# Four chained transformer layers over four batches: the head of each batch moved into the tail of the preceding one

## The chip, the core and the metric

The kernel runs on one core of a Trainium2 chip. Its time is the device time of one execution in microseconds (us). The engines named here are PE (TensorE, the matrix engine), ACT (ScalarE), DVE (VectorE), POOL (GpSimd) and SP (SyncE, which issues every DMA of this kernel). PE accumulates into PSUM, which has eight banks of 128 x 512 float32 words; everything else lies in SBUF.

## The reference

For each of four batches four layers follow each other. Each attends from 512 tokens `x` (512 features), or from the context, to 512 or 1024 keys.

```python
x = L0(x, ctx)   # layer norm, 16 heads of 32, attention to ctx, output projection, residual, GELU MLP 512-2048-512
x = L1(x, ctx)   # 32 query heads on 8 key heads of 16, additive mask, output projection, residual, layer norm
x = L2(x, ctx)   # queries from x, keys and values from normalised ctx, gated residual
x = L3(ctx, x)   # queries from x, keys and values from ctx and x together (1024 keys), RMS norm, GELU MLP
```

All is float32. Layer 0, whose beginning the change concerns, is

```python
z = layer_norm(x);  q = z @ q_w + q_b;  k = ctx @ k_w + k_b;  v = ctx @ v_w + v_b
x = x + softmax(q k^T * scale) v @ cproj_w + cproj_b
x = x + gelu(layer_norm(x) @ fc_w + fc_b) @ proj_w + proj_b
```

## The kernel before

A hardware loop (L619) runs its body once per batch; the body is unrolled, some 2,500 PE rows long. Ahead of the loop one block of code loads the first batch's `ctx` and `x`, the first two weights and the constants. At the end of the body every engine passes a barrier, clears its semaphores, passes another, and branches back (L1345 to L1347).

**Two halves of every number.** Matmuls run on operands rounded to the PE's fast 32-bit format. To keep precision each operand is held as a high half (the rounded value) and a low half (what rounding lost), and a product is three matmuls: high by high, low by high, high by low (L787 to L795). So each 512 x 512 weight has to be **split** before use: ACT copies it to a high half (L1078), then DVE (L1199) or POOL (L758) subtracts to make the low half; `low_by_vector` (L86) says which of the two. Activations are split in the same way: ACT copies, DVE subtracts (L1203, L1223, L1224).

**The order** is written by hand: `layer_steps` (L109) gives one list of steps per layer, and each engine walks the joined list (`STEPS`, L205) and issues its own part of each step, in that order. An engine's queue is strictly in this order; a wait in it holds all that stands behind.

**The steps that matter here**, at the head of layer 0 (L138 to L142):
- `ctxT c`: PE transposes 128 columns of the context into a PSUM bank; ACT and DVE split it to `ctx_high`, `ctx_low`.
- `split v`, `split k`, `split q`: layer 0's first three weights. In this kernel POOL makes the low halves of k and q.
- `norm x`: statistics on DVE (L1152, L1153, L1173), one power on POOL (`rstd`, L747), scaling on DVE (L1179) to `zrow`, which is the tile `at`.
- `xT z c`: PE transposes `zrow`, ACT applies weight and bias (L1055), DVE splits to `x_high` and a low half.
- `v t`: a quarter of the values, drained by DVE (L1239). `q u`, `k u`: four heads' queries or keys each, u from 0 to 3. **A q or k step has a long tail**: ACT drains its bank to `q_full` or `k_full` (L1094) and copies the high half (L1098), POOL makes the low half (L752), and SP then issues three DMAs of 256 KB, the **stacking** (L702), that lay the halves out in `qs` or `ks` for scores. `q_full` and `q_high` exist once, and so do `k_full` and `k_high`: the drain of the next q waits until the former q's stacking has landed (L1085 to L1087), and so for k.
- `emax`, `max`, `maxT`: row maxima of scores ahead of the softmax; `score`: the scores that ACT turns to exponentials (L1104).

`in_parts` (L90) cuts the q, k and v steps into four parts, each of three matmuls, and from the 18th part on puts one `emax` behind each.

**The ring.** The products of all these steps go through two PSUM banks in turn: the i-th such step takes bank i mod 2, and PE may start it when the step two places earlier has been drained (`take_ring`, L781).

At the other end of the body stands layer 3's MLP (L190 to L201): `up f` and `down f` for f from 0 to 3 in the order up0, up1, down0, up2, down1, up3, down2, down3, then `mlp_out` on DVE (two operations per quarter of the tokens, L1341 and L1342). SP loads the next batch's `ctx` at down0, its `x` and the v weight when up3 is done (L718 to L731), the k weight when down2 is done; after the last matmul it issues a small copy (L733) and the four stores of the result (L736).

Of the kernel before, what the change touches and what calls it, by code (L numbers as in the profile page):

```python
# [32 lines left out]
P = 128  # L33
# [75 lines left out]
def layer_steps(L):  # L109
# [130 lines left out]
def build(nc, A, out):  # L240
# [10 lines left out]
    with ctx:  # L251
# [50 lines left out]
        m32, mtmp = pt[0:1, 0, 0, :].bitcast(I32), pt[0:1, 0, 1, :]  # L302
        krow = [pt[0:1, 1, i, :] for i in range(2)]
# [35 lines left out]
        next_in, x_free = sem("next_in"), sem("x_free")  # L339
        ctx_in, mask_in = sem("ctx_in"), sem("mask_in")  # L340
# [67 lines left out]
        def wait_stacked(eng, g):  # L408
# [4 lines left out]
            if n == 0:  # L413
                eng.wait_ge(krows_in, 16 * (UB + 2))
            elif n == 1:
# [88 lines left out]
        high_home = {(0, "v"): hid_low[:, 0], (0, "k"): hid_low[:, 1], (0, "q"): hid_high[:, 1], (0, "o"): hid_low[:, 0],  # L504
# [16 lines left out]
        def wait_source(eng, step):  # L521

            if in_whole(step):
# [94 lines left out]

        with nc.Fori(0, B) as b:  # L619
            block = nc.Block()  # L620
            with block:

                @block.sync
                def _(sp):
# [22 lines left out]
                    for step in STEPS:  # L647
# [25 lines left out]
                        elif kind in ("q", "k"):  # L673
# [44 lines left out]
                        elif kind == "down" and n == 3 and step[2] in (0, 2):  # L718
                            if step[2] == 0:
                                sp.wait_ge(norm_done, N_NORM[("norm", 3, "mid")])  # L720
                                sp.dma_start(cx, tokens(A["ctx_2048"], b + 1)).then_inc(next_in, 16)
                            else:
                                wait_ring_full(sp, ("up", 3, NFB - 1, NC - 1))
                                sp.dma_start(xn, tokens(A["x"], b + 1)).then_inc(next_in, 16)
                        if step in LAST_USE:
# [3 lines left out]
                            elif i - len(WEIGHTS) < AHEAD:  # L729
                                wait_weights_used(sp, *WEIGHTS[i - WSLOTS])  # L730
                                sp.dma_start(weight_slot(i - len(WEIGHTS)), weight_source(i - len(WEIGHTS))).then_inc(next_in, 16)  # L731
                    sp.wait_ge(down_done, N_DOWN[("down", 3, NFB - 1)])
                    sp.dma_start(ks[96:99, 2].bitcast(F32), ks[96:99, 1].bitcast(F32)).then_inc(next_in, 16)  # L733
# [4 lines left out]
                    sp.wait_ge(next_in, 16 * (5 + AHEAD))  # L738
# [34 lines left out]
                def _(pe):  # L773
                    def need_weight(n, name):

                        if low_by_vector(n, name):
# [20 lines left out]
                    for whole in STEPS:  # L797
# [8 lines left out]
                        if kind in ("ctxT", "xT", "aT"):  # L806
                            if kind == "ctxT":
                                src, c = cx, step[1]
                            elif kind == "xT":
# [184 lines left out]
                        elif kind == "down":  # L994
                            f = step[2]
                            need_weight(n, f"down{f}")
                            pe.wait_ge(halves_done, N_HALVES[("up", n, f, NC - 1)])
# [3 lines left out]
                            for t in range(NT):  # L1001
# [8 lines left out]
                            last.then_inc(down_done, 1)  # L1010
# [3 lines left out]
                def _(act):  # L1014
                    for step in STEPS:
# [40 lines left out]
                        elif kind == "split":  # L1056
                            name = step[2]
                            if WINDEX[n, name] >= AHEAD:
                                act.wait_ge(*w_landed(n, name))

                            if name in MLP_ORDER[2:]:
# [3 lines left out]
                            elif (n, name) == (1, "k"):  # L1065
                                wait_weights_used(act, 0, "k")
# [66 lines left out]
                def _(dve):  # L1133
# [21 lines left out]
                    def norm(step):  # L1155
                        _, n, what = step
                        eps = LAYERS[n].eps
                        if what == "ctx":
                            dve.wait_ge(ctx_in, 16)
                        if what == "out":  # L1160
# [26 lines left out]
                    for step in STEPS:  # L1187
# [17 lines left out]
                        elif in_whole(step):  # L1205
# [11 lines left out]
                            elif n == 0 and step[2] == "z":  # L1217
                                high, low = x_high[:, step[3], :], x_lows[0][:, step[3], :]
                                if step[3] == 0:
                                    dve.wait_ge(krows_in, 16 * (UB + 2))  # L1220
# [198 lines left out]
```

## Time and profile before

| | |
|---|---|
| median of 3 runs | 3979.01 us (3972.64 to 3999.62) |
| profiled execution | 3976.22 us, span of its trace 3974.4 us, mean granted PE clock 0.938 |
| busy, share of the span | PE 3409.1 us (86%), DVE 1950.8 (49%), ACT 1447.2 (36%), POOL 596.8 (15%) |
| DMA | 279.52 MB, 34.2% of 16 engines on SP's queue |

A granted clock of 1.00 is 2.4 GHz, 0.50 is 1.2 GHz. A timeline row begins with the start and the duration in us, then engine, source line, operation, output<-input and count; in square brackets stands how long the engine had been idle and who ended that. "SPq" rows are the issue of a DMA, not its transfer. A row of windows holds the stretch, its length, the busy us of PE, PEld (weight loads), DVE, ACT and POOL with the number of instructions, the granted clock, the busy share of the DMA engines and GB/s.

### The profile page before, as it was taken

How to read it: one execution, taken by the hardware profiler on the slowest of the kernel's cores; microseconds unless marked ns; L12 is line 12 of the kernel's file. 1: busy time of each engine (PE TensorE's matmuls, PEld its weight loads, DVE VectorE, ACT ScalarE, POOL GpSimd, SP SyncE). 2: the span in 40 equal slices, each digit the busy share in tenths (PEclk: the TensorE clock that was granted, in tenths of full speed). 3: DMA queues.
4: the chain of work that ended last, by engine and by line, in shares of the span. 5: the costliest groups of instructions: out<-in, count | busy, mean ns of one | idle time of the engine just before them, and what ended most of it. 6: DMA issues, size and time to landing. Idle time of an engine off the chain costs nothing. (4 is left out here: it accounts for less than half of the span.)

```text
span 3974.4 us, 45118 instructions
## 1 busy us (share of the span) xinstructions
PE 3409.1 (86%) x16256; PEld 2225.0 (56%) x16256; DVE 1950.8 (49%) x3360; ACT 1447.2 (36%) x1600; POOL 596.8 (15%) x296
## 2 busy tenths in 40 slices
PE   4898988899689898889968989888996998978989
PEld 3475554537547555453744755545474575554537
DVE  3555544545355554354445555535444545553644
ACT  2432334253143233525224323343422433434342
POOL 4110022110111002211011100321102110022110
PEclk9998999999799899999989999999997999999999
DMA  5342233612434224361343331535035232153513
GB/s 115 53 132 38 33 65 64 97 28 88 93 51 132 38 33 69 63 94 28 103 88 57 117 49 23 83 62 88 20 110 95 64 102 42 23 98 54 81 30 109
DMA packets 156081, 279.52 MB, mean 70 GB/s; under 512 B 15896, under 2 KB 22812, under 8 KB 155824
## 3 DMA queue, kind: packets, MB, share of 16 engines
q1 hardware_dynamic: 155860, 276.48, 34.2%
q8 instruction: 150, 2.46, 0.3%
q14 instruction: 71, 0.58, 0.0%
HBM read 160.82 MB, written 4.19 MB: 42 GB/s over the span
## 5 line engine op out<-in xcount | busy, mean ns | idle before, releaser
L1104 ACT ACTIVATE pt<-score_banks 128x1024 f32<-128x1024 f32 x768 | 759.6, 1022 | 833.9 <-PE score_banks L928 463.1
L1270 DVE TENSOR_REDUCE mcol<-bank 128x1 f32<-128x512 f32 x512 | 348.2, 689 | 330.7 <-PE bank L896 326.0
L924 PE MATMUL score_banks<-qs,ks 99*128 99x512 f32 (+1 forms) x1280 | 425.6, 410 | 22.9 <-ACT pt L1104 19.9
L1267 DVE CUSTOM_DVE_ANT_0 bank<-bank,wide 128x512 f32<-128x512 f32 x416 | 284.6, 708 | 238.6 <-PE bank L896 238.0
L896 PE MATMUL bank<-ks,qs 97*128 97x512 f32 (+1 forms) x768 | 325.4, 440 | 71.2 <-DVE mcol L1270 40.5
L1253 DVE TENSOR_REDUCE mcol<-score_banks 128x2 f32<-128x1024 f32 x256 | 301.1, 1222 | 171.6 <-PE score_banks L887 171.1
L924 PEld LDWEIGHTS score_banks<-qs,ks 99*128 99x128 f32 (+1 forms) x1280 | 236.3, 191 | 155.5 <-ACT pt L1104 80.1
L896 PEld LDWEIGHTS bank<-ks,qs 97*128 97x128 f32 (+1 forms) x768 | 145.2, 191 | 305.1 <-issue 257.0
L769 POOL TENSOR_TENSOR at<-at,rden 128x512 f32<-128x512 f32 x64 | 95.8, 1497 | 1352.5 <-DVE rden L1312 1352.5
L965 PE MATMUL bank<-pt,v 128*32 128x512 f32 x2048 | 281.8, 623 | 0.0
L967 PE MATMUL bank<-pt,ones 128*32 128x512 f32 x2048 | 275.1, 609 | 0.0
L1295 DVE STREAM_TRANSPOSE denT<-bank 128x512 f32<-128x512 f32 x80 | 57.3, 716 | 358.3 <-PE bank L967 263.2
L990 PE MATMUL bank<-x_high,w_high 128*128 128x512 f32 x512 | 202.7, 396 | 3.9 <-ACT rden L1055 3.1
L928 PE MATMUL score_banks<-ks,ident_r 128*128 128x512 f32 x512 | 205.2, 401 | 0.0
L927 PE MATMUL score_banks<-ks,ident_r 128*128 128x512 f32 x512 | 204.5, 399 | 0.0
L1199 DVE TENSOR_TENSOR w_low<-w,w_high 128x2048 fp32r<-128x2048 f32 x60 | 137.5, 2292 | 130.4 <-ACT w_high L1078 130.4
L991 PE MATMUL bank<-x_high,w_low 128*128 128x512 f32 x512 | 200.9, 392 | 0.0
L992 PE MATMUL bank<-x_low,w_high 128*128 128x512 f32 x512 | 200.5, 392 | 0.0
L1006 PE MATMUL score_banks<-w_low,hid_high 128*128 128x512 f32 x512 | 199.3, 389 | 0.0
L1005 PE MATMUL score_banks<-w_high,hid_low 128*128 128x512 f32 x512 | 199.3, 389 | 0.0
L1004 PE MATMUL score_banks<-w_high,hid_high 128*128 128x512 f32 x512 | 199.3, 389 | 0.0
L887 PE MATMUL score_banks<-ks,qs 97*128 97x512 f32 x512 | 172.3, 419 | 19.4 <-issue 9.7
(209 smaller groups left out, 5893.2 us busy)
## 6 DMA issues: line engine op xcount, KB each, us to landing
ks<-k_high SPq DMA_DIRECT2D x136, 256.0 KB, 5.7
w<-in_up SPq DMA_DIRECT2D x32, 1024.0 KB, 5.0
w<-in_down SPq DMA_DIRECT2D x32, 1024.0 KB, 5.4
qs<-q_high SPq DMA_DIRECT2D x112, 256.0 KB, 7.0
ks<-k_full SPq DMA_DIRECT2D x72, 256.0 KB, 7.1
w<-in_v SPq DMA_DIRECT2D x17, 1024.0 KB, 5.4
w<-in_q SPq DMA_DIRECT2D x16, 1024.0 KB, 5.7
qs<-q_full SPq DMA_DIRECT2D x64, 256.0 KB, 6.9
```

The lines of the kernel that those rows point to most:

```text
L896: nc.tensor.matmul(o[:, :], q_of(g)[0:L.row + 1, j, t * P:(t + 1) * P], k_of(g, h, kh)[0:L.row + 1, :], start=True, stop=True).then_inc(ri ...
L924: last = nc.tensor.matmul(o, k_of(g, kt // NT, kh)[0:L.row + 3, kt % NT * P:(kt % NT + 1) * P], q_of(g)[0:L.row + 3, j, :], start=True, st ...
L927: nc.tensor.matmul(o, ident_r[:, :], maskT[:, 0, kt, :], start=False, stop=False)
L928: last = nc.tensor.matmul(o, ident_r[:, :], maskT[:, 1, kt, :], start=False, stop=True)
L965: nc.tensor.matmul(num[rows, :], v_at(n, kt)[:, f0:f0 + 32], p_, start=kt == 0, stop=kt == L.kt - 1)
L967: last = nc.tensor.matmul(den[rows, :], ones[:, :], p_, start=kt == 0, stop=kt == L.kt - 1)
L990: nc.tensor.matmul(o[:, :], high[:, c, cols], x_high[:, c, :], start=(c == 0), stop=False)
L991: nc.tensor.matmul(o[:, :], low[:, c, cols], x_high[:, c, :], start=False, stop=False)
L1104: nc.scalar.activation(pt[:, i % PTB], score_banks[:, 2 * (i % 2):2 * (i % 2) + 2, :], ACT.Exp, scale=L.scale).then_inc(exp_done, 1)
L1253: nc.vector.tensor_reduce(mcol[:, g % 2, h, 4 * j + t:4 * j + t + 2], early_bank(e), AX.X, ALU.max).then_inc(emax_done, 1)
L1267: nc.vector.tensor_tensor_reduce(bank[:, :], bank[:, :], wide[:, 0, t, :], 1.0, LOWEST, ALU.add, ALU.max, col).then_inc(free_of(step), 1)
L1270: ins = nc.vector.tensor_reduce(col, bank[:, :], AX.X, ALU.max)
```

## The change

The loop is turned. The steps `ctxT`, `norm x`, `split v`, `split k` and `xT z` of a batch leave the head of its own body and stand in the last MLP of the body before: `ctxT` behind up3's predecessor up2, the rest around down3, whose quarters (`part`) are issued in two groups with `xT z` between. What the first batch needs is done by six new blocks of code ahead of the loop, one engine's result being handed to the next by the barrier between blocks; the last batch prepares a batch that never runs. To make room, k's high half lies in `qs[:, 3]`, so `k 3` now precedes `q 3` and SP restores one row of `qs` behind it; the low half of q is DVE's; the key-mask rows lie in `wide`; the small copy at the end is issued when down2 is done. The lone counter of the next batch's loads becomes one per load.

```diff
+BEFORE_BATCH = ((0, "v"), (0, "k"))
 def low_by_vector(n, name):
-    return (n, name) == (0, "v") or (name in MLP_ORDER and (n, name) != (3, "up0"))
+    return (n, name) in ((0, "v"), (0, "q")) or (name in MLP_ORDER and (n, name) != (3, "up0"))
...
-        steps = [("ctxT", c) for c in range(NC)] + [split(0, "v"), split(0, "k"), split(0, "q")]
-        steps += [("norm", 0, "x"), v(0), v(1), k(0)] + [("xT", 0, "z", c) for c in range(NC)]
-        steps += in_parts([q(0), k(1), q(1), v(2), v(3), q(2), k(2), q(3), k(3)], early(done), 17)
+        steps = [split(0, "q"), v(0), v(1), k(0)]
+        steps += in_parts([q(0), k(1), q(1), v(2), v(3), q(2), k(2), k(3), q(3)], early(done), 17)
...
         for i, name in enumerate(MLP_ORDER):
             f = int(name[-1])
+            if (n, name) == (3, f"down{NFB - 1}"):
+                steps += [("norm", 0, "x"), split(0, "v")]
+                steps += [("part", ("down", n, f), t) for t in range(2)]
+                steps += [("xT", 0, "z", c) for c in range(NC)] + [split(0, "k")]
+                steps.append(("part", ("down", n, f), 2))
             steps += [("up", n, f, m) for m in range(NC)] if name[:2] == "up" else [("down", n, f)]
+            if (n, name) == (3, "up2"):
+                steps += [("ctxT", c) for c in range(NC)]
...
+        with nc.Block() as block:
+            @block.tensor      # 16 transposes of ctx
+            @block.scalar      # high halves of the v and k weights
+            @block.vector      # statistics of x
+        with nc.Block() as block:
+            @block.gpsimd      # rstd
+            @block.scalar      # ctx_high
+            @block.vector      # low halves of the v and k weights
+        with nc.Block() as block:
+            @block.vector      # zrow, ctx_low
+        with nc.Block() as block:
+            @block.tensor      # 16 transposes of zrow
+        with nc.Block() as block:
+            @block.scalar      # weight and bias, in place in PSUM
+        with nc.Block() as block:
+            @block.vector      # x_high and its low half
         with nc.Fori(0, B) as b:
...
+                            if (kind, n, u) == ("k", 0, 3):
+                                wait_ring_full(sp, step)
+                                sp.dma_start(qs[96:97, 3].bitcast(F32), qs[96:97, 0].bitcast(F32)).then_inc(qrow3_in, 16)
...
-                    sp.wait_ge(down_done, N_DOWN[("down", 3, NFB - 1)])
-                    sp.dma_start(ks[96:99, 2].bitcast(F32), ks[96:99, 1].bitcast(F32)).then_inc(next_in, 16)
+                        if step == ("down", 3, NFB - 2):
+                            wait_weights_used(sp, 3, f"down{NFB - 2}")
+                            sp.dma_start(ks[96:99, 2, 0].bitcast(F32), ks[96:99, 1, 0].bitcast(F32)).then_inc(next_in, 16)
```

(The bodies of the new blocks are given by a remark each.)

**ACT, at the head of layer 0**, from the drain of `q 2` to the first exponentials; `bank4` and `bank5` are the two ring banks, `k_stacked` and `q_stacked` the counters of landed stacking DMAs. Before:

```order
L1094 ACTIVATE q_full<-bank4,c_q0 128x512 [waits q_stacked,ring_full]
L1098 ACTIVATE q_high<-q_full 128x512 [waits ring_free0]
L1094 ACTIVATE k_full<-bank4,c_k0 128x512 [waits k_stacked,ring_full]
L1098 ACTIVATE k_high<-k_full 128x512 [waits ring_free0]
L1094 ACTIVATE q_full<-bank5,c_q0 128x512 [waits q_stacked,ring_full]
L1098 ACTIVATE q_high<-q_full 128x512 [waits ring_free1]
L1094 ACTIVATE k_full<-bank5,c_k0 128x512 [waits k_stacked,ring_full]
L1098 ACTIVATE k_high<-k_full 128x512 [waits ring_free1]
L1104 ACTIVATE pt<-score_banks 128x1024 [waits score_full] x4
```

and with the change:

```order
L1198 ACTIVATE q_full<-bank4,c_q0 128x512 [waits q_stacked,ring_full]
L1202 ACTIVATE q_high<-q_full 128x512 [waits ring_free0]
L1198 ACTIVATE k_full<-bank4,c_k0 128x512 [waits k_stacked,ring_full]
L1202 ACTIVATE k_high<-k_full 128x512 [waits ring_free0]
L1198 ACTIVATE k_full<-bank5,c_k0 128x512 [waits k_stacked,ring_full]
L1202 ACTIVATE k_high<-k_full 128x512 [waits ring_free1]
L1198 ACTIVATE q_full<-bank5,c_q0 128x512 [waits q_stacked,ring_full]
L1202 ACTIVATE q_high<-q_full 128x512 [waits ring_free1]
L1208 ACTIVATE pt<-score_banks 128x1024 [waits score_full] x4
```

Two drains of k now follow each other, and `k 3` and `q 3` have changed places on `bank5`: the step that must wait for the other's drain of that bank is now `q 3`.

**DVE, at the end of the body**, from the last weight's low half to the first quarter of `mlp_out`. Before:

```order
L1199 TENSOR_TENSOR w_low<-w,w_high 128x2048 [waits w_high_done]
L1341 TENSOR_TENSOR score_banks<-score_banks,r_down 128x512 [waits down_done]
L1342 TENSOR_TENSOR x<-score_banks,x 128x512 [waits by_vector]
```

and with the change, the rows of the other three quarters of the statistics and of two of the four chunks of `xT z` being left out:

```order
L1305 TENSOR_TENSOR w_low<-w,w_high 128x2048 [waits w_high_done]
L1256 BN_STATS stats<-v 128x6 [waits next_x_in]
L1257 BN_AGGR mv<-stats 128x2 [waits by_vector]
L1279 TENSOR_SCALAR var<-mv 128x4 [waits by_vector]
L1285 TENSOR_SCALAR at<-v,mv,rstd 128x512 [waits rstd_done]
L1305 TENSOR_TENSOR w_low<-w,hid_low 128x2048 [waits by_vector,w_high_done]
L1329 CAST x_high<-rden 128x512 [waits down_done,ring_free1]
L1330 TENSOR_TENSOR hid_high<-rden,x_high 128x512 [waits by_vector]
L1329 CAST x_high<-denT 128x512 [waits ring_free0]
L1330 TENSOR_TENSOR hid_high<-denT,x_high 128x512 [waits by_vector]
L1447 TENSOR_TENSOR score_banks<-score_banks,r_down 128x512 [waits down_done]
L1448 TENSOR_TENSOR x<-score_banks,x 128x512 [waits by_vector]
```

The normalisation, v's low half and the split of `xT z` now stand on DVE ahead of all of `mlp_out`, and so ahead of the stores.

## Rows read from the trace of the kernel before

**Rows 1.** Windows: layer 3's last MLP, then `xT z` and `q 0`

```profile
996.00:997.00 1.00, 1.00 (x7) 0.81 (x6) 0.00 (x0) 0.00 (x0) 0.00 (x0) 1.00 0.20 74
...
999.80:1010.70 10.90, 10.90 (x49) 8.73 (x47) 4.17 (x6) 0.00 (x0) 0.00 (x0) 1.00 0.28 98
...
1048.40:1055.60 7.20, 2.51 (x17) 1.64 (x16) 4.71 (x8) 4.21 (x6) 1.26 (x1) 0.91 0.45 69
1055.60:1060.90 5.30, 5.29 (x13) 4.14 (x14) 0.00 (x0) 0.00 (x0) 0.00 (x0) 0.50 0.48 57
```

**Rows 2.** Timeline of the turn from the first to the second batch

```profile
1011.63 3.76 SPq L736 DMA_DIRECT2D out<-x  x4
...
1019.36 0.79 SPq L631 DMA_DIRECT2D w<-in_q  x1
...
1021.16 1.12 PE L828 MATMUL bank<-ident,v 128*128 128x128 f32 x4 [10.41 <-issue]
...
1023.95 1.97 PE L828 MATMUL bank<-ident,v 128*128 128x128 f32 x8 [0.81 <-DVE ctx_low L1203]
```

**Rows 3.** DMA issues from 1018 to 1030 us: KB, us to landing

```profile
w<-in_q SPq DMA_DIRECT2D x1, 1024.0 KB, 5.7
```

**Rows 4.** Timeline of the second batch's head, to the drain of `k 0`

```profile
1028.38 2.29 DVE L1199 TENSOR_TENSOR w_low<-w,hid_low 128x2048 fp32r<-128x2048 f32 x1 [1.11 <-ACT hid_low L1078]
1030.04 1.90 ACT L1078 ACTIVATE hid_high<-w 128x2048 fp32r<-128x2048 f32 x1
1030.22 4.89 POOL L758 TENSOR_TENSOR w_low<-w,hid_low 128x2048 fp32r<-128x2048 f32 x1 [113.99 <-ACT hid_low L1078]
1030.59 0.69 DVE L1152 BATCH_NORM_STATS2 stats<-v 128x6 f32<-128x512 f32 x1
...
1034.36 0.78 DVE L1173 TENSOR_SCALAR var<-mv 128x4 f32<-128x4 f32 x1
...
1039.59 1.00 POOL L747 TENSOR_TENSOR rstd<-var,minus_half 128x4 f32<-128x4 f32 x1
1040.63 2.29 DVE L1179 TENSOR_SCALAR at<-v,mv,rstd 128x512 f32<-128x512 f32 x4 [5.49 <-POOL rstd L747]
...
1048.62 0.69 ACT L1094 ACTIVATE k_full<-bank,c_k 128x512 f32<-128x512 f32 x1 [16.68 <-PE bank L793]
```

**Rows 5.** Timeline of the q and k steps, to the first exponentials

```profile
1051.33 1.32 SPq L702 DMA_DIRECT2D ks<-k_high  x2
...
1061.10 0.69 ACT L1094 ACTIVATE q_full<-bank,c_q 128x512 f32<-128x512 f32 x1 [6.85 <-PE bank L793]
...
1072.22 0.69 ACT L1094 ACTIVATE q_full<-bank,c_q 128x512 f32<-128x512 f32 x1 [6.90 <-DMA qs<-q_high]
...
1073.05 0.77 PE L853 MATMUL bank<-hid_low,ctx_high 128*128 128x512 f32 x1 [3.69 <-ACT q_full L1094]
...
1084.42 0.69 ACT L1094 ACTIVATE q_full<-bank,c_q 128x512 f32<-128x512 f32 x1 [10.85 <-PE bank L793]
...
1091.33 0.69 ACT L1094 ACTIVATE k_full<-bank,c_k 128x512 f32<-128x512 f32 x1 [5.56 <-PE bank L793]
...
1096.82 0.47 PE L791 MATMUL bank<-ctx_high,hid_low 128*128 128x512 f32 x1 [0.40 <-ACT q_full L1094]
...
1101.75 1.09 PE L924 MATMUL score_banks<-qs,ks 99*128 99x512 f32 x4
...
1102.50 0.69 ACT L1094 ACTIVATE k_full<-bank,c_k 128x512 f32<-128x512 f32 x1 [5.16 <-DMA ks<-k_full]
...
1103.76 2.84 ACT L1104 ACTIVATE pt<-score_banks 128x1024 f32<-128x1024 f32 x3
```

**Rows 6.** DMA busy tenths in 40 slices of 1050 to 1064 us

```profile
DMA  0000000399899899899899700000000000000000
```

**Rows 7.** Timeline of the first batch: loop entry, `q 0`, first exponentials

```profile
26.25 1.28 ACT L1020 ACT_TABLE_LOAD   x1 [0.66 <-PEq L575]
...
68.99 0.69 ACT L1094 ACTIVATE q_full<-bank,c_q 128x512 f32<-128x512 f32 x1 [5.97 <-PE bank L793]
...
111.72 3.77 ACT L1104 ACTIVATE pt<-score_banks 128x1024 f32<-128x1024 f32 x4
```

More of the change, by code:

```diff
@@ L300, in build @@
         m8 = sb("m8", [1, S], U8)
-        m32, mtmp = pt[0:1, 0, 0, :].bitcast(I32), pt[0:1, 0, 1, :]
-        krow = [pt[0:1, 1, i, :] for i in range(2)]
+        m32, mtmp = wide[0:1, 1, 0, :].bitcast(I32), wide[0:1, 1, 1, :]
+        krow = [wide[0:1, 1, 2 + i, :] for i in range(2)]
         stash = qs[100:101, 0, 0, :]
@@ L339, in build @@
         next_in, x_free = sem("next_in"), sem("x_free")
+        next_ctx_in, next_x_in = sem("next_ctx_in"), sem("next_x_in")
+        next_w_in = [sem(f"next_w_in{i}") for i in range(AHEAD)]
+        qrow3_in = sem("qrow3_in")
+        first_done = ctx.enter_context(nc.semaphore("first_done"))
         ctx_in, mask_in = sem("ctx_in"), sem("mask_in")
@@ L521, in wait_source @@
         def wait_source(eng, step):
+            if step[0] == "ctxT" or step[:3] == ("xT", 0, "z"):
+                return
             if in_whole(step):
@@ L617, in _ @@
                 dve.wait_ge(gate_set, 3)
+        with nc.Block() as block:
+            @block.tensor
+            def _(pe):
+                for c in range(NC):
+                    for t in range(NT):
+                        nc.tensor.transpose(banks[c][:, t * P:(t + 1) * P], cx[:, t, c * P:(c + 1) * P], ident[:, :])
+            @block.scalar
+            def _(act):
+                for n, name in BEFORE_BATCH:
+                    nc.scalar.activation(halves(n, name)[0], w_raw(n, name), ACT.Copy)
+            @block.vector
+            def _(dve):
+                for t in range(NT):
+                    nc.vector.bn_stats(stats[:, t, :], xn[:, t, :]).then_inc(first_done, 1)
+                dve.wait_ge(first_done, NT)
+                for t in range(NT):
+                    nc.vector.bn_aggr(mv[:, t, :], stats[:, t, :]).then_inc(first_done, 1)
+                dve.wait_ge(first_done, 2 * NT)
+                nc.vector.tensor_scalar(var[:, :], mv[:, :, 1], LAYERS[0].eps, None, ALU.add)
@@ new lines, in build, with _ @@
+        with nc.Block() as block:
+            @block.gpsimd
+            def _(pool):
+                nc.gpsimd.tensor_tensor(rstd[:, :], var[:, :], minus_half[:, :], ALU.pow)
+            @block.scalar
+            def _(act):
+                for c in range(NC):
+                    nc.scalar.activation(ctx_high[:, c, :], banks[c][:, :], ACT.Copy)
+            @block.vector
+            def _(dve):
+                for n, name in BEFORE_BATCH:
+                    high, low = halves(n, name)
+                    nc.vector.tensor_tensor(low, w_raw(n, name), high.bitcast(F32), ALU.subtract)
@@ new lines, in build, with _ @@
+        with nc.Block() as block:
+            @block.vector
+            def _(dve):
+                for t in range(NT):
+                    nc.vector.tensor_scalar(zrow[:, t, :], xn[:, t, :], mv[:, t, 0:1], rstd[:, t:t + 1], ALU.subtract, ALU.mult)
+                for c in range(NC):
+                    nc.vector.tensor_tensor(ctx_low[:, c, :], banks[c][:, :], ctx_high[:, c, :].bitcast(F32), ALU.subtract)
+        with nc.Block() as block:
+            @block.tensor
+            def _(pe):
+                for c in range(NC):
+                    for t in range(NT):
+                        nc.tensor.transpose(banks[c][:, t * P:(t + 1) * P], zrow[:, t, c * P:(c + 1) * P], ident[:, :])
@@ new lines, in build, with _ @@
+        with nc.Block() as block:
+            @block.scalar
+            def _(act):
+                for c in range(NC):
+                    nc.scalar.activation(banks[c][:, :], banks[c][:, :], ACT.Identity, bias=bias["b10"][:, c:c + 1],
+                                         scale=bias["w10"][:, c:c + 1])
+        with nc.Block() as block:
+            @block.vector
+            def _(dve):
+                for c in range(NC):
+                    nc.vector.tensor_copy(x_high[:, c, :], banks[c][:, :]).then_inc(first_done, 1)
+                dve.wait_ge(first_done, 3 * NT)
+                for c in range(NC):
+                    nc.vector.tensor_tensor(x_lows[0][:, c, :], banks[c][:, :], x_high[:, c, :].bitcast(F32), ALU.subtract)
@@ L737, in _ @@
                                      ).then_inc(out_stored, 16)
-                    sp.wait_ge(next_in, 16 * (5 + AHEAD))
+                    sp.wait_ge(next_in, 16 * 3)
+                    sp.wait_ge(next_ctx_in, 16)
+                    sp.wait_ge(next_x_in, 16)
+                    for i in range(AHEAD):
+                        sp.wait_ge(next_w_in[i], 16)
                 @block.gpsimd
@@ L1000, in _ @@
                             high, low = halves(n, f"down{f}")
-                            for t in range(NT):
+                            for t in chunks:
                                 o, cols = score_banks[:, t, :], slice(t * P, (t + 1) * P)
@@ L1057, in _ @@
                             name = step[2]
-                            if WINDEX[n, name] >= AHEAD:
+                            if (n, name) in BEFORE_BATCH:
+                                act.wait_ge(next_w_in[WINDEX[n, name]], 16)
+                            else:
                                 act.wait_ge(*w_landed(n, name))
-                            if name in MLP_ORDER[2:]:
+                            if (n, name) in BEFORE_BATCH:
+                                wait_weights_used(act, 3, f"down{NFB - 2}")
+                            elif name in MLP_ORDER[2:]:
                                 wait_weights_used(act, n, MLP_ORDER[MLP_ORDER.index(name) - 2])
@@ L1159, in norm @@
                             dve.wait_ge(ctx_in, 16)
+                        if what == "x":
+                            dve.wait_ge(next_x_in, 16)
                         if what == "out":
```

24 lines of the change are left out of this document (16 added, 8 removed).

## The prediction

> **What bounds the kernel now.** I read the shares of busy time first: TensorE leads, so time in which it waits, or runs at half clock, is what can be won or lost. The windows come next. In layer 3's last MLP TensorE is full at granted clock 1.00 (10.90 of 10.90 us, 49 matmuls, so 0.22 us each), while `q 0` of the next batch runs at 0.50 (13 in 5.3 us, 0.41 us each) [rows 1]. The timeline of the turn shows why that stretch is poor: the last store's issue ends at 1011.63 + 3.76 = 1015.39, TensorE starts at 1021.16 after 10.41 us idle [rows 2], and `q 0` is drained only at 1061.10 [rows 5]. In these 45.7 us the chain is: block change, weights, splits, statistics, POOL's `rstd` behind POOL's own 4.89 us split, `at`, `xT z`, `k 0`, `q 0` [rows 4]. From there to the first exponentials at 1103.76 it is another 42.7 us [rows 5], and there the profile names DMA as a releaser: `q 1` waits for `qs<-q_high`, `k 3` for `ks<-k_full`. The DMA slices show one stack busy in slices 7 to 23 of 0.35 us, about 5.8 us [rows 6]. So the head is in two halves: one bound by a chain that the change takes away, one paced by stacking DMAs.
>
> The sum goes against the profiled execution, 3976.22 us; the median of three, 3979.01, is 2.8 above it. Four batches mean four bodies, three turns between batches, four heads and one entry.
>
> **A. The end of the body, four times: +7.4 us each.** `ctxT` behind up2 puts 16 transposes on a full TensorE: 2.51 us [rows 1], 4.1 with the waits for ring banks that have to be drained (a choice: twice a drain of 0.69 [rows 4] and its handoff). The bounds are 2.5 and the 4.8 that the same step takes in the head (1021.16 to 1025.92 [rows 2]). The input x lands at about 997.0, where the DMA share falls to 0.20 [rows 1]; it is issued behind up3, so 1001.1 now. Normalisation follows on DVE, POOL and DVE: 4.55 from 1030.59 to the end of `var`, 1.00 for `rstd`, 2.29 for `at` [rows 4], 0.25 of handoffs: `zrow` stands at 1009.2. TensorE does two quarters of down3 before it wants it: 1003.9 to 1009.3. So that wait is nothing, but without margin; each microsecond by which x or `rstd` comes later is paid. `xT z` adds 2.9 (2.51 and a handoff or two), and TensorE ends at 1010.7 + 4.1 + 2.9 = 1017.7, 7.0 later.
>
> DVE is later still. From 1009.2 it has v's low half, 2.29 [rows 4], four chunks of `xT z` at 1.1 to 1.2 (eight pieces in 4.71 us [rows 1]), so 1015.9, and only then `mlp_out`, of which three quarters used to lie beside down3 (six pieces, 4.17 us [rows 1]): four pairs at 1.45 with handoffs end at 1021.7. The last of four store issues (3.76 / 4 = 0.94 each [rows 2]) ends at 1022.8 against 1015.39: +7.4. POOL's split of k, 4.89 [rows 4], ends at about 1021.4 beside it. If `mlp_out` were no tail, 7.0 would remain by TensorE, 5.0 with bare transposes; with x 4 us late it is 11.4. I keep 5 and 12 as ends.
>
> **B. From the last store's issue to the drain of `q 0`, three times: 45.7 becomes 20.5, so -25.2 each.** The block change stays: TensorE starts at +5.8 and q's weights are issued at +4.0 (1021.16 and 1019.36 [rows 2]). They land 5.7 us later [rows 3], at +9.7; ACT's split, 1.90, and DVE's, 2.29 [rows 4], end at +14.1 with handoffs. Meanwhile `v 0` and `v 1` are 24 matmuls, half of them at half clock after the idle turn: 12 x 0.41 + 12 x 0.22 = 7.6, and a little for starting, so +13.6. Their drain stands on DVE behind the wait for q's split, so a bank is free at +14.8; `k 0` ends at +17.6, `q 0` at +20.3, its drain starts at +20.5. What disappears is ctx's transposes and splits, both splits of v and k, the normalisation and `xT z`. Ends: all 36 further matmuls at half clock would add 2.7 for each dozen, so 28; if DVE did not hold `v 0`, 18.
>
> **C. From the drain of `q 0` to the first exponentials, four times: 42.7 becomes 53.8, so +11.1 each.** This is the give-back. Before, `k 0` drained at 1048.62 and `q 0` at 1061.10, 12.5 us apart; `k 0`'s stack, issued at 1051.33 [rows 4, 5], was over before `q 0`'s. Now they are 2.7 us apart, and the stacks queue: `q 0`'s begins when `k 0`'s ends. Counted from the drain of `q 0`, `q 1`, which waits for that stack, drains at +13.9 (+11.1 before: 1072.22). TensorE idles as it did before `v 3` (3.69 us, [rows 5]). `q 2` follows at +26.3 (12.2 later, as before: 1084.42), `k 2` at +33.2 (6.9 later: 1091.33). Then the order matters: `k 3` must wait until `k 2` is stacked, 11.2 us from drain to drain (1091.33 to 1102.50), so +44.4. Before, that wait cost TensorE nothing: it had issued `k 3`'s matmuls at 1096.82 behind `q 3`, and the first scores at 1101.75 did not need the drain [rows 5]. Now `q 3` follows `k 3` on the same bank and starts at +45.2, 6.9 us after TensorE ran dry. It takes 4.9 at full clock (1096.82 to 1101.75), and 7.0 if the idle time halves the clock, as `v 3`'s 0.77 us matmul behind 3.69 us idle suggests; I take 7.0. `q 3` ends at +52.2, and the exponentials follow 1.6 later or 2.0 (1101.75 to 1103.76): +53.8. Ends: 0, if something else covers the wait, and +13.
>
> SP's small added copy of one row waits for `q 3`'s bank to be full, ahead of the stacks of `k 3`; at an issue of well under a microsecond (four cost 3.76) I price it at nothing, since the scores of unit 3 come long after. The `wide` rows, the counters and the earlier copy at the end move no work on this path.
>
> **D. The first batch: +7.6 once.** The six blocks put their work ahead of the loop, which was entered at 26.25 with 0.66 us for the transition [rows 7]. Their longest engines take: transposes 5.0 or two ACT splits beside statistics; two low halves 4.6; `zrow` and `ctx_low` 4.9 (2.29, four times 0.6, a wait); transposes 3.9; four drains 2.9; four chunks 4.6 [rows 1, 2, 4]: 25.9, and six transitions of 0.67 make 29.9. The loop is entered at 56.1. In exchange entry to `q 0`'s drain was 42.7 (26.25 to 68.99) and becomes 20.4, which is B without the back edge: -22.3. Net +7.6; ends +3 and +14.
>
> **The sum:** 4 x 7.4 - 3 x 25.2 + 4 x 11.1 + 7.6 = 29.6 - 75.6 + 44.4 + 7.6 = +6.0, so **3982 us**. The change wins 25 us where the loop turns and loses 18.5 around it.
>
> **Rivals.** *No give-back* (C is 0): the queue of stacks has slack, or TensorE's early steps reach over `k 3`'s wait. For it: the first batch needs the same 42.7 us (68.99 to 111.72 [rows 7]) though its `k 0` and `q 0` are not spaced alike. Against it: the profile names `ks<-k_full` as releaser of `k 3`, and `q 3` now stands behind that. It gives 3982 - 44 = 3938, at the edge of 1% faster. Chance 0.16.
>
> *Block changes cost what the back edge costs* (the other side: slower). Entering the loop took 0.66 us [rows 7], but the back edge 1015.39 to 1021.16, 5.8 us [rows 2]; if each of the six new blocks costs 5.8, D grows by 6 x 5.1 = 31 to 39, and the time is 4013. It decides from about 5 us for a transition; below 2 it adds less than 8. The row of the only forward transition speaks against it. The Trainium skill, "Runtime: NRT & Kernel Launch", section "Instruction fetch mechanics", states: "Branching breaks sequential prefetch." A jump outside what is fetched then waits for a DMA fetch. By that rule each new block could pay the larger price and the sum would be this rival's; the 0.66 us at loop entry does not agree, the 5.8 us of the back edge does. Chance 0.13.
>
> *The clock falls in the last MLP.* The stretch is at 1.00 because TensorE never pauses [rows 1]. `ctxT` waits for drains in it, and `xT z` for `zrow`; behind 3.69 us idle the clock was low [rows 5]. If two stretches per batch run at half clock for about 5 us each, as long as the one of `q 0` [rows 1], 2.5 us are lost in each: 4 x 5 = +20, 4002. My gaps there are under 1 us each, which speaks against it; x arriving late would make one. Chance 0.15.
>
> **How the numbers follow.** My forecast has 0.56, and its time is 3982. Of the errors of its terms, A's ends give -10 to +18, B's -8 to +23, C's +8 above, D's -5 to +6; taken together as independent, some -20 and +25. Two in ten left out, the range goes down to the first rival, 3940, and up to the second, 4015. One per cent, 40 us, is about what a measurement of this kernel can tell from no change. Faster by that needs less than 3939: half of the first rival and the tail of the forecast, 0.11. Slower needs more than 4019: a third of the block rival, a quarter of the clock's, and a tail, 0.11. Same 0.78.
>
> **What would show it.** In the profile after: the loop entered at about 56 us; a pause of about 1.5 us in all around `ctxT` and none before `xT z`; last store issue 5 us behind TensorE's last matmul, DVE working between; `q 0` drained 20.5 us behind that issue; `q 1` 13.9 behind `q 0`; about 7 us idle on TensorE ahead of `q 3`, released by ACT's `k_full`, itself waiting for `ks<-k_full`. I am wrong in C if that idle time is absent, in A if TensorE waits for `zrow`, in B if `q 0` waits for its weights, in D if entry is beyond 65 us.

## The result: 0.23% slower, no change by the bound of 1%

Timed in turn with the kernel before, the changed kernel takes 3995.4 us (median of 20 runs) against 3988.8; the ratio is 1.0023, 95% interval [1.0012, 1.0034], some 9 us. The forecast was +6 us and 3982; counted from this median instead of the one profiled run, +6 would be 3995. The profiled execution of the changed kernel took 3992.16, that of the kernel before 3976.22, 12.5 under its median (its 20 runs span 3966 to 4005). So the two profiles differ by 16 us where the medians differ by 6.6, and terms below are read from profiles with that in mind.

The page of the changed kernel, its span, busy shares, and the packets of one instruction queue (packets, MB, share):

```profile
span 3990.3 us, 45220 instructions
...
PE 3415.5 (86%) x16288; PEld 2224.6 (56%) x16288; DVE 1969.9 (49%) x3391; ACT 1457.3 (37%) x1610; POOL 581.0 (15%) x293
...
q14 instruction: 88, 0.71, 0.1%
```

Busy shares tell nothing here: TensorE is 86% busy as before. The gain and the loss are in where it waits. I cut every batch at four marks: the end of the last store's issue, the drain of `q 0`, the first exponentials, and ACT's table load at layer 3's MLP.

| stretch, sum over the batches | before | changed | difference | forecast |
|---|---|---|---|---|
| A: table load to last store issued, 4 times | 359.4 | 384.5 | +25.2 | +29.6 |
| B: last store issued to `q 0`, 3 turns | 136.6 | 78.4 | -58.2 | -75.6 |
| C: `q 0` to first exponentials, 4 times | 175.5 | 228.8 | +53.4 | +44.4 |
| D: start to `q 0` of the first batch | 69.0 | 70.9 | +1.9 | +7.6 |
| the rest, exponentials to table load, 4 times | 3230.7 | 3224.7 | -6.0 | 0 |
| all | 3971.2 | 3987.4 | +16.3 | +6.0 |

The rest holds next to no changed code; its four pieces lie between 803 and 813 us within one execution of the kernel before, and over all kernels timed here their sum lies between 3223 and 3246, so -6 is scatter. The net came near because misses for the worse (B 17, C 9) met others for the better (A 4, D 6) and that scatter: that it came so near is in part luck.

**The entry**, timeline of the changed kernel (start, us, engine, line, operation, count, idle time before and releaser):

```profile
26.23 3.65 PE L641 MATMUL bank<-ident,v 128*128 128x128 f32 x16 [26.23 <-PEq L592]
...
30.19 2.07 ACT L666 ACTIVATE ctx_high<-bank 128x512 fp32r<-128x512 f32 x4 [0.27 <-PEq L636]
...
39.63 3.65 PE L687 MATMUL bank<-ident,at 128*128 128x128 f32 x16 [9.75 <-PEq L674]
...
51.94 1.28 ACT L1182 ACT_TABLE_LOAD   x1 [5.63 <-PEq L696]
```

The six blocks take 25.7 us, to 51.94 from 26.25 [rows 7]. A transition is cheap: ACT's two splits in the first block end at 29.93 and its next work starts at 30.19, 0.27 later; the other five take 0.27 to 0.34. From entry to `q 0` is 19.0 instead of 42.7.

**The end of the body and the turn**, timeline of the changed kernel, batch 1 to 2:

```profile
1011.43 0.70 DVE L1256 BATCH_NORM_STATS2 stats<-v 128x6 f32<-128x512 f32 x1 [3.44 <-DMA v<-in_x]
...
1019.28 1.03 PE L926 MATMUL bank<-ident,at 128*128 128x128 f32 x8
1025.42 0.69 DVE L1447 TENSOR_TENSOR score_banks<-score_banks,r_down 128x512 f32<-128x512 f32 x1
1026.86 4.47 SPq L827 DMA_DIRECT2D out<-x  x4
1037.06 0.29 SPq L719 DMA_DIRECT2D m<-in_mask  x1
1037.52 0.80 PE L951 MATMUL bank<-hid_low,ctx_high 128*128 128x512 f32 x1 [9.89 <-issue]
1038.28 1.48 SPq L717 DMA_DIRECT2D w<-in_q  x1
1044.97 1.91 ACT L1182 ACTIVATE hid_high<-w 128x2048 fp32r<-128x2048 f32 x1 [6.67 <-DMA w<-in_q]
1049.86 0.80 PE L888 MATMUL bank<-ctx_high,qs 128*128 128x512 f32 x1 [5.13 <-DVE v L1345]
1057.72 0.69 ACT L1198 ACTIVATE q_full<-bank,c_q 128x512 f32<-128x512 f32 x1 [1.38 <-PE bank L890]
```

`xT z` at 1019.28 has no idle time: the normalisation is in time, with 0.5 us to spare (DVE's scaling to `at` ends at 1018.79), so nearly without margin, as forecast. DVE is the last engine. Between the last store's issue, 1031.33, and SP's next DMA are now 5.73 us; in the kernel before they were 2.7, from 1015.39 [rows 2] to

```profile
1018.13 0.29 SPq L633 DMA_DIRECT2D m<-in_mask  x1
```

TensorE waits 5.13 us for `v 0`'s drain, which stands on DVE behind the split of q, whose weights land late.

**The q and k steps**, changed kernel, same batch, in time's order:

```profile
1066.28 0.69 ACT L1198 ACTIVATE k_full<-bank,c_k 128x512 f32<-128x512 f32 x1 [7.20 <-DMA ks<-k_full]
1072.48 0.69 ACT L1198 ACTIVATE q_full<-bank,c_q 128x512 f32<-128x512 f32 x1 [4.85 <-DMA qs<-q_high]
1073.22 0.50 PE L951 MATMUL bank<-hid_low,ctx_high 128*128 128x512 f32 x1 [1.57 <-ACT q_full L1198]
1084.59 0.69 ACT L1198 ACTIVATE q_full<-bank,c_q 128x512 f32<-128x512 f32 x1 [10.76 <-DMA qs<-q_high]
1085.33 0.80 PE L888 MATMUL bank<-ctx_high,qs 128*128 128x512 f32 x1 [2.67 <-ACT q_full L1198]
1095.12 0.69 ACT L1198 ACTIVATE k_full<-bank,c_k 128x512 f32<-128x512 f32 x1 [9.18 <-PE bank L890]
1106.00 0.69 ACT L1198 ACTIVATE k_full<-bank,c_k 128x512 f32<-128x512 f32 x1 [9.53 <-DMA ks<-k_full]
1106.83 0.77 PE L888 MATMUL bank<-x_high,hid_high 128*128 128x512 f32 x1 [6.44 <-ACT k_full L1198]
1114.88 0.69 ACT L1198 ACTIVATE q_full<-bank,c_q 128x512 f32<-128x512 f32 x1 [7.53 <-PE bank L890]
1116.14 2.84 ACT L1208 ACTIVATE pt<-score_banks 128x1024 f32<-128x1024 f32 x3
```

The chain that was forecast is there. The stacks queue: `k 0`'s three DMAs land at 1062.0, 1064.1 and 1066.2, `q 0`'s, issued from 1060.5 on, at 1068.3, 1070.3 and 1072.4, one every 2.1 us. So `q 1` drains 14.8 us behind `q 0`. Later TensorE is idle for 6.44 us ahead of `q 3`, released by ACT's drain of `k 3`, itself released by the stack `ks<-k_full`. New is the 2.67 us ahead of `k 2` (1085.33). In the kernel before, the same step started behind 0.40 to 0.45 us in the first three batches and behind 1.06 us in the fourth, where it drained 9.5 us behind `q 2` at a granted clock of 0.62; the second batch and the fourth:

```profile
1085.25 0.47 PE L791 MATMUL bank<-ctx_high,hid_low 128*128 128x512 f32 x1 [0.40 <-ACT q_full L1094]
...
3052.70 0.47 PE L791 MATMUL bank<-ctx_high,hid_low 128*128 128x512 f32 x1 [1.06 <-ACT q_full L1094]
```

The wait is for `q 2`'s drain. Before, that drain was released by TensorE, at 1084.42; now it waits for `q 1`'s stack, at 1084.59, for TensorE is done sooner: `v 3`, which stood behind 3.69 us idle [rows 5], now stands behind 1.57 us (1073.22) and takes 4.3 us instead of 6.6. Windows (busy us of PE, PEld, DVE, ACT, POOL with counts, then granted clock, DMA share, GB/s) of `v 3` with the change, and of its first 5.5 us before:

```profile
1073.20:1077.50 4.30, 4.28 (x18) 3.50 (x19) 2.12 (x2) 0.63 (x1) 1.28 (x1) 1.00 1.08 127
...
1073.00:1078.50 5.50, 5.45 (x13) 4.33 (x14) 1.23 (x1) 0.57 (x1) 1.27 (x1) 0.52 1.07 126
```

and of three stretches of the changed kernel, `k 2`, `q 3` and `k 0`:

```profile
1084.50:1096.00 11.50, 9.35 (x23) 6.89 (x24) 4.47 (x6) 2.17 (x4) 1.28 (x1) 0.55 0.69 135
1104.00:1116.00 12.00, 7.85 (x19) 5.75 (x20) 1.78 (x3) 2.41 (x4) 1.28 (x1) 0.51 0.60 79
1049.80:1054.60 4.80, 4.74 (x12) 3.74 (x13) 0.60 (x2) 0.00 (x0) 0.00 (x0) 0.52 0.01 3
```

These three follow 2.67, 6.44 and 5.13 us of idle time and run near the lower clock level, 0.5 or 1.2 GHz.

### The profile page after: what moved, and what is told of

Read it like the earlier page. It is cut to its first block and busy times, and to the rows that moved or that the text cites. A ratio compares the mean times of both kernels' runs of the same rounds, so it can differ in the third digit from the quotient of the medians.

```text
span 3990.3 us, 45220 instructions
## 1 busy us (share of the span) xinstructions
PE 3415.5 (86%) x16288; PEld 2224.6 (56%) x16288; DVE 1969.9 (49%) x3391; ACT 1457.3 (37%) x1610; POOL 581.0 (15%) x293
## 5 line engine op out<-in xcount | busy, mean ns | idle before, releaser
L985 PE MATMUL score_banks<-ks,qs 97*128 97x512 f32 x512 | 177.6, 431 | 21.2 <-issue 11.1
```

## The experiments

Times are medians and ratios to the kernel before, run in turn. "To the changed kernel" divides by 1.0023.

**1. `q 3` before `k 3` again.** k's high half needs another place for that, and SP's added copy of one row goes ahead of `q 3`'s stacks instead of `k 3`'s.

```diff
-in_parts([q(0), k(1), q(1), v(2), v(3), q(2), k(2), k(3), q(3)], early(done), 17)
+in_parts([q(0), k(1), q(1), v(2), v(3), q(2), k(2), q(3), k(3)], early(done), 17)
-(0, "k"): qs[:, 3]
+(0, "k"): ks[:, 2, 1]    # and the high half of (3, "down3") in qs[:, 3]
```

> The changed kernel with q 3 before k 3 again (k's high half lies in ks[:, 2, 1], the high half of layer 3's last down weight in qs[:, 3]). Theory: the larger part of the give-back behind q 0 is the order: k 3 waits 10.9 us for k 2's stack and q 3 stands behind it. From the drain of q 0 to the first exponentials 56.8 becomes 43 to 47 us, 4 x 10 to 14 = 40 to 56 us in all: 3939 to 3955 where the changed kernel takes 3995, so 0.8 to 1.2% faster than the kernel before. Rival: the queue of stacks paces the whole head, whatever the order; then 56.8 stays within 3 us and the total within 12 us of the changed kernel.

3967.8 us, 0.9941 [0.9925, 0.9958], 0.8% under the changed kernel and short of the 3939 to 3955 expected. From `q 0` to the exponentials 48.2, 49.7, 49.7, 49.3 us.

```profile
1073.73 0.80 PE L889 MATMUL bank<-ctx_high,ks 128*128 128x512 f32 x1 [2.62 <-ACT q_full L1199]
...
1083.52 0.69 ACT L1199 ACTIVATE k_full<-bank,c_k 128x512 f32<-128x512 f32 x1 [9.18 <-PE bank L891]
1088.30 0.69 ACT L1199 ACTIVATE q_full<-bank,c_q 128x512 f32<-128x512 f32 x1 [3.43 <-PE bank L891]
1094.69 0.69 ACT L1199 ACTIVATE k_full<-bank,c_k 128x512 f32<-128x512 f32 x1 [5.04 <-DMA ks<-k_full]
1095.95 1.92 ACT L1209 ACTIVATE pt<-score_banks 128x1024 f32<-128x1024 f32 x2
```

In this timeline `q 3` drains 4.8 us behind `k 2`, and `k 3`'s wait is covered again. The order costs 7 to 9 us a batch, the larger part of the give-back, and the rival that the queue alone paces the head falls. It is less than the 10 to 14 expected; `k 2` still starts behind 2.62 us idle and takes 10.5 us, and experiment 3, where that wait is gone in three batches, is shorter there by 4 to 5 us.

**2. `v` drained ahead of q's split.**

```diff
-steps = [split(0, "q"), v(0), v(1), k(0)]
+steps = [v(0), v(1), split(0, "q"), k(0)]
```

> The changed kernel with the split of q's weight behind v 0 and v 1 in the list of steps, so that DVE drains v before it waits for q's high half. Theory: k 0 starts without the 5.1 us of idle time and runs at full clock, so its drain comes 7 to 8 us earlier; q 0 is bound by its split and drains 3 to 5 us earlier; k 0's stack is then out of q 0's way, and q 1 follows q 0 after 11 to 12.5 us instead of 14.7. In all 6 to 8 us in each of 4 heads: 24 to 32 us under the changed kernel. Rival: what counts is when q's weights land; q 0 drains at most 3 us earlier and the stacks give that back, so 0 to 12 us in all.

3963.3 us, 0.9926 [0.9904, 0.9948], 1.0% under the changed kernel. `q 0` drains 20.5 to 23.1 us behind the last store's issue instead of 26, as expected. But `q 1` follows after 14.0 to 14.2 in three batches, and only in one after 12.2. The timeline of the third batch shows why:

```profile
2014.28 1.92 ACT L1182 ACTIVATE hid_high<-w 128x2048 fp32r<-128x2048 f32 x1 [5.97 <-DMA w<-in_q]
2019.48 0.69 ACT L1198 ACTIVATE k_full<-bank,c_k 128x512 f32<-128x512 f32 x1 [3.28 <-PE bank L890]
...
2022.78 0.69 ACT L1198 ACTIVATE q_full<-bank,c_q 128x512 f32<-128x512 f32 x1 [1.94 <-PE bank L890]
```

`k 0` and `q 0` both moved up and are still only 3.3 us apart. Of the summed stretches B is 13.6 us shorter and D 4.2; C gives 5.9, nearly all of it in that one batch.

**3. Both.**

> Both edits together. If the two losses are separate (theory), the gains add: 64 to 88 us under the changed kernel, 3907 to 3931. If one resource paces the head (rival: the queue of stacks), the second edit gains nothing once the first is made: 40 to 56 us.

3941.5 us, 0.9870 [0.9850, 0.9890], 1.5% under the changed kernel. The profiles' spans drop by 25.6, 27.7 and together 50.6 us: the losses are separate, and the rival that the second edit gains nothing behind the first falls. The sum stays under the 64 to 88 expected because the first part does. C is 44.3 to 44.4 in three batches, 48.2 in one. In the former `k 2` starts behind 0.31 us idle:

```profile
1065.14 0.50 PE L889 MATMUL bank<-ctx_high,ks 128*128 128x512 f32 x1 [0.31 <-ACT q_full L1199]
```

and drains 6.8 us behind `q 2`; in the latter it starts behind 1.10 us and drains 9.5 behind, at a granted clock of 0.62.

**4. Half of the stacked rows.** The output is not the reference's: half of the rows of q and k in layer 0, those of `k 2` excepted, keep old values (the start of the program sets `qs` and `ks` whole to 1).

```diff
-sp.dma_start(stack[hd * i:hd * (i + 1)].bitcast(F32), stacking[i][:, :])
+sp.dma_start(stack[hd * i:hd * i + hd // 2].bitcast(F32), stacking[i][0:P // 2, :])   # layer 0, all but k 2
```

> The changed kernel in which layer 0's stacking DMAs of q and k (but those of k 2) copy half of the rows; the other rows keep old values, and the start of the program sets qs and ks to 1 whole. Theory: stacks pace the steps of the head: q 1 follows q 0 after about 9 us instead of 14.7, q 2 after 9 instead of 12.1, and from the drain of q 0 to the exponentials 56.8 becomes about 46: 40 us in all. Rival: TensorE at half clock paces them (k 2 and q 3 run at 0.50): then that stretch shrinks by less than 4 us, 16 in all.

3952.2 us, 0.9911 [0.9887, 0.9935].

```profile
1048.75 0.69 ACT L1199 ACTIVATE q_full<-bank,c_q 128x512 f32<-128x512 f32 x1 [1.40 <-PE bank L891]
...
1057.57 0.69 ACT L1199 ACTIVATE q_full<-bank,c_q 128x512 f32<-128x512 f32 x1 [1.66 <-DMA qs<-q_high]
...
1094.79 1.92 ACT L1209 ACTIVATE pt<-score_banks 128x1024 f32<-128x1024 f32 x2
```

`q 1` follows `q 0` after 8.8 us, `q 2` after 9.8 more, and C is 46.0 to 46.3: as the theory of the stacks said, but for `q 2`, where it had 9, and far from the rival's 53.

**5. SP's program made longer** (32 increments of a semaphore in the kernel before, which bring it from 351 to 383 instructions, the changed kernel's number).

```diff
+for _ in range(32):
+    sp.sem_inc(x_free, 1)
```

> The kernel before, with 32 redundant increments of a semaphore in SP's body (in layer 3's MLP, where SP waits anyway), so that SP's program is as long as in the changed kernel. Disputed: why q's weights are issued 7.0 us behind the last store's issue in the changed kernel and 4.0 before. Theory: the length of SP's code; the lag becomes about 7.0, the total changes by less than 10 us, since POOL's chain covers those weights there. Rival: it is something else in the changed kernel (its further waits and counters); the lag stays at 4.0.

> The padded kernel before once more, timed in rounds: one run gave 4004.7 against 3984.5. Theory: the turn alone is longer, 3 x 3.5 = 10 us (q 0 drains 49.2 instead of 45.5 us behind the last store's issue), 0.25% slower. Rival: SP's longer program costs elsewhere in the body too: 20 us, 0.5%.

A single execution took 4004.7 us; ten of the same kernel have the median 3992.5, 1.0015 [0.9999, 1.0031], which by itself does not tell it from the kernel before. The marks do. SP's stores and first DMAs of the next body, in the second profile:

```profile
1022.98 3.28 SPq L738 DMA_DIRECT2D out<-x  x4
1032.55 0.29 SPq L633 DMA_DIRECT2D m<-in_mask  x1
...
1033.78 0.52 SPq L631 DMA_DIRECT2D w<-in_q  x1
```

1026.26 to 1032.55 is 6.29 us; the other turns have 5.5 to 5.9, where the unpadded kernel had 2.7. `q 0` drains at 49.0 to 49.3 behind the last store's issue instead of 45.2 to 45.8. The theory holds; the rival of 20 us rested on the one execution. That POOL's chain would hide the delay was wrong: `q 0` paid all of it.

**6. SP's program made shorter**, 348 instructions, in the kernel with both edits, and last in the changed kernel itself.

```diff
-sp.dma_start(dst, src, ...).then_inc(const_in, 16)      # 23 constants
+act.dma_start(dst, src, ...).then_inc(const_in, 16)
-(nc.sync, nc.vector, nc.scalar, nc.gpsimd, nc.tensor)[i % 5].sem_clear(s)
+(nc.vector, nc.scalar, nc.gpsimd, nc.tensor)[i % 4].sem_clear(s)
```

> The kernel with both edits (3941 us), SP's program shortened: ACT issues the constants at the start, and the other four engines clear the semaphores at the end of the body. Theory: the length of SP's program makes it 3 us late at each turn (in the padded kernel 5.8 instead of 2.7 us from the last store's issue to SP's next DMA); here it is 2.7 again, q's weights are issued after 4.0 instead of 7.0, and q 0 drains 1 to 3 us earlier in three turns, until TensorE's 48 matmuls bound it: 3 to 9 us under the kernel with both edits. Rival: SP restarts late because of what else the change put into its body; the lag stays at 5.8 to 6.2.

> The changed kernel with SP's program shortened alone (constants issued by ACT, semaphores cleared by the other four engines). Theory: in the changed kernel DVE's drain of v 0 waits for q's split, so 3 us less at SP's restart are 3 us at q 0: it drains about 23 instead of 26 us behind the last store's issue in three turns, 9 us under the changed kernel, and the time is that of the kernel before within 0.2%. Rival: the late start hides behind something else at the turn; q 0 stays at 25.5 to 26.5.

The changed kernel with it: 3989.8 us, 1.0011 [0.9997, 1.0024], 0.1% under the changed kernel where 9 us were expected, with intervals that overlap. The marks are clear: B falls from 78.4 to 66.3 us. SP's next DMA comes 3.3 us behind the last store's issue, at 1035.13,

```profile
1030.67 4.46 SPq L827 DMA_DIRECT2D out<-x  x4
1038.43 0.29 SPq L719 DMA_DIRECT2D m<-in_mask  x1
```

`q 0` drains at 21.6 to 22.9 instead of 26, and the page has

```profile
q14 instruction: 71, 0.58, 0.1%
```

as before the change (71 packets, 0.58 MB), where the changed and the padded kernel have 87 or 88. In the kernel with both edits it is 3937.1 us, 0.9885 [0.9868, 0.9903]: `q 0` at 19.6 to 21.3 instead of 21.1 to 21.4, and the ratio lies inside the interval of that kernel. There TensorE's 48 matmuls bound `q 0`, not SP: between the turn and `q 0` TensorE waits once, 0.3 us.

**7. Three that gained nothing** over the kernel with both edits.

```diff
# k first
+steps = [k(0), v(0), v(1), split(0, "q")]
# q's weight early: the load stands behind down3, ahead of the stores
+sp.dma_start(weight_slot(AHEAD), weight_source(AHEAD)).then_inc(next_q_in, 16)
# that, and k and q first
+steps = [k(0), split(0, "q"), v(0)]
+in_parts([q(0), k(1), v(1), q(1), v(2), v(3), q(2), k(2), q(3), k(3)], early(done), 21)
```

> The kernel with both edits (3941 us), and k 0 ahead of v 0 and v 1. Theory: stacks queue because k 0 and q 0 come close together; here k 0 is drained about 12 us behind the last store's issue instead of 16 to 18, its stack is done before q 0's begins, and q 1 follows q 0 after 11 to 12.5 us instead of 13.8: 6 to 10 us under the kernel with both edits, 3931 to 3935. Rival: q 0's own stack sets q 1; then 0 to 3 us.

> The kernel with both edits, and q's weights loaded as soon as down3 has released their place, ahead of the stores, instead of at the head of the next body. Theory: q 0 waits for its weights; without that it drains about 18.8 us behind the last store's issue instead of 21.2, in three turns, and one wait less in the first batch: 7 to 10 us under the kernel with both edits. Rival: the megabyte delays the stores, and the body ends later by up to 3 us a batch: no gain, or 5 us slower.

> As the one before, and the order k 0, v 0, q 0, k 1, v 1, q 1, v 2, v 3, q 2, ...: the steps that are stacked come first, the values fill the waits. Theory: q 0 drains 16 to 17 us behind the last store's issue instead of 21.2, and q 1 at 12 to 13 behind it: 5 to 7 us a batch, 20 to 28 us under the kernel with both edits, 3913 to 3921. Rival: the stacks' queue gives it back, since k 1's stack now goes ahead of q 1's: 10 us or less.

3941.9, 3940.0 and 3942.7 us; 0.9888 [0.9872, 0.9905], 0.9885 [0.9865, 0.9904], 0.9893 [0.9876, 0.9910]. With k first, `q 1` does come 11.1 us behind `q 0`, as the theory of the stacks wants, but `q 0` itself drains at 23.2 to 24.1. The third version drains it at 21.2 to 22.9, not at 16 to 17. With the early weight, the rival held in another form: the stores' issue ends as before, but TensorE restarts 7.0 to 7.4 us behind it and SP 7.3 to 8.2, and the mask rows, which DVE takes ahead of v, land late:

```profile
1025.28 0.79 PE L955 MATMUL bank<-hid_low,ctx_high 128*128 128x512 f32 x1 [10.68 <-issue]
1029.40 0.41 DVE L1255 TENSOR_SCALAR wide<-m 1x512 f32<-1x512 uint8 x1 [11.60 <-DMA m8c<-in_mask_cols]
...
1036.71 0.50 PE L892 MATMUL bank<-x_high,hid_high 128*128 128x512 f32 x1 [0.27 <-DVE w_low L1312]
```

TensorE has no wait left ahead of `q 0` (0.27 us), and `q 0` still drains at 21.5: three steps ahead of it bound it.

**8. The best version**: both edits, the short SP, and only `k 0` and `v 0` ahead of `q 0`.

```diff
-steps = [v(0), v(1), split(0, "q"), k(0)]
+steps = [split(0, "q"), k(0), v(0)]
+in_parts([q(0), k(1), v(1), q(1), v(2), v(3), q(2), k(2), q(3), k(3)], early(done), 21)
```

> As the one before, and the order k 0, v 0, q 0, k 1, v 1, q 1, v 2, v 3, q 2, ...; DVE makes q's low half ahead of v 0's drain. Theory: q 0 stands behind 24 matmuls of k 0 and v 0 instead of 36, drains 17 to 18 us behind the last store's issue instead of 21.2, and k 0's stack is done before its own: 12 to 20 us under the kernel with both edits, 3921 to 3929. Rival: with k 0 first, TensorE at half clock at the turn makes q 0 late, and the stacks set the rest: within 6 us of the kernel with both edits.

3921.8 us, 0.9842 [0.9824, 0.9859]: 1.6% faster than the kernel before. Its median is 20 us under that of the kernel with both edits, but the kernel before was itself 5 us slower when that one was timed; by the ratios, 0.9842 against 0.9870, it is some 11 us, and 15 to 17 against the short SP of experiment 6.

```profile
1031.63 1.92 ACT L1183 ACTIVATE hid_high<-w 128x2048 fp32r<-128x2048 f32 x1 [4.56 <-DMA w<-in_q]
1033.45 0.67 ACT L1199 ACTIVATE k_full<-bank,c_k 128x512 f32<-128x512 f32 x1
...
1039.02 0.69 ACT L1199 ACTIVATE q_full<-bank,c_q 128x512 f32<-128x512 f32 x1 [4.24 <-PE bank L891]
```

The last store's issue ended at 1020.03, so `q 0` drains 19.0 us behind it (18.3 and 18.6 in the other turns), a little later than the 17 to 18 expected. C is 43.7 to 44.6, so the head takes 62.2 to 62.7 us where the changed kernel takes 82.6 to 84.8.

## Why the prediction was right, and where its steps were not

The forecast, no change by 1%, held for its reason: the turn's gain is paid back, mostly in the head behind it.

- **A held.** +6.3 a batch against +7.4. The pause around `ctxT` is 1.6 us against 1.5, x lands in time, no wait stands before `xT z`, DVE ends last, 3.2 us behind TensorE instead of 4.0.
- **B failed in one step:** "The block change stays: TensorE starts at +5.8 and q's weights are issued at +4.0". TensorE starts at +6.2, but q's weights are issued at +7.0 to +7.4. Of 5.6 us lost against the forecast in a turn, experiments 5 and 6 give 3.4 to 4.4 to the length of SP's program. The other part is `k 0`: I took it at full clock, 2.7 us, and behind 5.13 us idle it took 5.1 at 0.52. The parts overlap, for with the short SP the idle time ahead of `k 0` is 0.7 to 1.95. (The upper end had a slip: a dozen matmuls at half clock cost 2.3 us more by rows 1, not 2.7, so 27 and not 28.) That `v 0`'s drain stands behind q's split was foreseen, and experiment 2 shows that it need not.
- **C held in mechanism; two sizes were off.** `q 1` at +13.9 was 14.7; the idle time ahead of `q 3`, 6.9, was 6.4; what that waits for is what I named. I had taken `k 2` at 6.9 us behind `q 2`, as in three batches before (the fourth has 9.5); it took 9.3 to 10.5, at 0.55 in the batch shown, behind a wait of 2.67 us that had been 0.40. What I had missed: TensorE does not idle ahead of `v 3` as it did (3.69 us). It idles 3.90 ahead of `v 2` and 1.57 ahead of `v 3`, which then runs at 1.00, and what it saves there it waits ahead of `k 2`. `q 3` came 8.6 to 8.9 us behind `k 3` where I had 7.8. Experiments 1 and 4 show the two causes, order and stacks, each moving what it should.
- **D was too dear:** 25.7 us for the blocks, 29.9 forecast, 2.2 of the difference in the transitions (0.3 us each instead of 0.67), and entry to `q 0` shorter by 23.8 instead of 22.3.
- **The rivals.** *No give-back* is refuted by C. *Block changes that cost what the back edge costs* did not occur: 0.3 us each. The rule of the Trainium skill that I weighed there ("Runtime: NRT & Kernel Launch", "Instruction fetch mechanics") did not bite at the forward blocks; it bears on the back edge, below. *A falling clock in the last MLP* did not occur: the granted clock is 1.00 from 935 to 1028, through the pauses of 1.16 us around `ctxT` and 0.52 within `xT z`. The clock fell in the head, where I had allowed for it only in `v 0` and `q 3`.
- **The range.** The ends of the four terms (C's lower one is the first rival and left out), added as independent, give some -14 and +31, not -20 and +25; the measured +9 lies inside either.

## What to carry to other kernels

Work moved off a chain lets the transfers behind it start close together; where they share a queue, part of the gain is paid back at the next step that waits for one. Put no step whose inputs are ready behind one that waits. Spreading the transfers pays only if the step that counts does not come later for it: with `k 0` far ahead, `q 1` came sooner and `q 0` later, for nothing. A short wait on TensorE can cost itself and the lower clock of the matmuls behind it: ahead of `k 2`, 0.4 us became 2.7, and the step behind it 2.4 to 3.6 longer, and 1.1 us was enough twice. It does not always: 1.6 to 1.9 us ahead of `v 3` in the same heads and 1.2 us around `ctxT` left the clock at 1.00, and which wait lowers it is not settled here. When code is added in a loop or ahead of it, look at the restart of every engine at the back edge, not only of the busiest one.

## What the hardware showed that I had not expected

SP restarts 2.7 to 2.8 us behind its last store in a program of 351 instructions, 5.5 to 6.3 in one of 383, and 3.2 to 3.3 in one of 348. It is not the length of the loop's body alone: of the 32 instructions more, the changed kernel has 28 ahead of the loop, in the new blocks, and 4 in it, the padded one all in it. What both share is that the branch back stands 32 instructions further on in SP's program. The fetches agree: 71 packets of instructions on q14 with the short programs, 87 or 88 with the long ones, 0.13 MB more over four bodies, about 32 KB each. The Trainium skill ("Runtime: NRT & Kernel Launch", "Instruction fetch mechanics") gives most engines an instruction memory of 32 KiB in two blocks and lets a branch to a target outside them wait for a fetch. The rows agree with that in kind, and the extra 32 KB a body is as much as these two blocks hold; that SP waits for just these packets was not shown. At which length between 351 and 383 the step lies was not tried.
